# A mixture-of-experts router whose token places are made one expert at a time, tokens on partitions, with two matmuls for the ranks

### What is the reference?

```python
logits = xf @ router_w.T                      # N = 8192 tokens, E = 8 experts
topw, topi = jax.lax.top_k(jax.nn.softmax(logits, axis=-1), 2)
topw = topw / (topw.sum(-1, keepdims=True) + 1e-06)
order = jnp.lexsort((-fw, fe))                # by expert, then by falling weight
rank = jnp.arange(N * K) - starts[se]
keep = rank < capacity                        # capacity = 1280 tokens of each expert
eo = silu(x[kept] @ wg[e]) * (x[kept] @ wu[e]) @ wd[e]      # F = 1024
out = xf*0 .at[st].add(eo * weight * keep)
```

### What was edited?

Places are no longer made for all experts at once with an expert on partitions. After the threshold is found, it is spread to all partitions (`thr_all`, with the high half from a float32 matmul in the sixth round and the low half from one in the tenth). For one expert at a time, `keep_marks` compares that expert's column of `wT` (128 x 64) with the threshold, `rank` on PE multiplies the two 128 x 64 marks by `rank_w` (ranks within a tile) and by `ones_sq` (totals of a tile), and `find_places` on DVE makes one short scan of the totals and five small operations. Expert 0 goes through it in `route`, expert 1 after the first list, and expert e+2 in the down stage of expert e. The last of these, for a ninth expert, is made and never used. `route` on POOL takes over the multiplication of `ex` by the reciprocal sum. The maxima stand earlier in the rounds, and the one-hot `first_v` on ACT one place earlier among the weight splits.

```diff
+ranks = t3[:, :, :].rearrange("p t e -> p (t e)")[:, 0:2 * NT]
+places = t3[:, :, :].rearrange("p t e -> p (t e)")[:, 2 * NT:4 * NT]
+RANKS_AT, TOTALS_AT = slice(P, 2 * P), slice(2 * P, 3 * P)
...
+SHADOW = ((5, 6), (7, 8), (9, 10), (11, 12), (13,))
...
+    for k in range(CUTS):
+        gs.mark(pool.memset(enough_t[:, k:k + 1], float(C) - (0 if k < BY_DVE else N / 2)))
+    gs.mark(pool.memset(thr_all[:, E:], 0))
+    gs.mark(pool.memset(w_all[:, 4 * P:], 0.0))
+    gs.step(pool.memset(rank_w[:, :], -1.0))
+    gs.step(pool.affine_select(out=rank_w[:, :], in_=rank_w[:, :], compare_op=ALU.is_gt, fill=0.0, base=0,
+                               pattern=[[-1, P]], channel_multiplier=1))
+    gs.step(pool.affine_select(out=rank_w[:, :], in_=rank_w[:, :], compare_op=ALU.not_equal, fill=ASIDE, base=0,
+                               pattern=[[-1, P]], channel_multiplier=1))
...
+    def route(S):
+        for h in range(2):
+            ex, m4 = route_part(t1, h), route_part(v4, h)
+            pool.wait_ge(S.cent_ready, 2 * h + 2)
+            pool.tensor_tensor(ex, ex, bc(m4, 2, E), mult).then_inc(S.ex_ready, 1)
     def list_piece(S, n, i):
...
+        route(S)
         for j in range(RING):
...
-            if k == 2:
+            if k == 1:
...
-            ch.step(dve.reciprocal(m4, m4))
-            ch.mark(dve.tensor_tensor(second, second, bc(m2, 2, E), ALU.is_equal))
-            ch.step(dve.tensor_tensor(ex, ex, bc(m4, 2, E), mult))
+            dve.reciprocal(m4, m4).then_inc(S.cent_ready, 1)
+            ch.wait()
+            ch.step(dve.tensor_tensor(second, second, bc(m2, 2, E), ALU.is_equal))
...
+            dve.wait_ge(S.ex_ready, 2 * h + 2)
...
+        def amax_part(n):
+            if S.scaled:
+                return
+            if n < 12:
+                ch.mark(weight_amax(S, n // 4, 0, n % 4))
+            elif n == 12:
+                ch.wait()
+                dve.tensor_reduce(am[:, :], am4[:, :, :], AX.X, ALU.max).then_inc(S.amax_ready, 1)
+            else:
+                weight_top(S, 0)
...
         if not S.scaled:
...
+        for n in range(2):
+            amax_part(n)
...
-        def amax_part(n):
-            if not S.scaled and n < 12:
-                ch.mark(weight_amax(S, n // 4, 0, n % 4))
         for r in range(ROUNDS):
...
             if r == 0:
-                ch.mark(dve.tensor_copy(wS[:, :], bank[3][:, :]))
+                amax_part(2)
             if r >= 3:
-                amax_part(r - 3)
+                amax_part(r)
...
             if r < ROUNDS - 1:
...
-        ch.mark(dve.tensor_scalar(thr_i[:, 0:1], thr_f[:, :], float(LOWS), None, mult))
...
         for r in range(ROUNDS, 2 * ROUNDS):
...
-            for n in range(2):
-                amax_part(2 + 2 * (r - ROUNDS) + n)
-            digit_of(r)
+            for n in SHADOW[r - ROUNDS]:
+                amax_part(n)
             if r < 2 * ROUNDS - 1:
+                digit_of(r)
...
-        ch.step(dve.scalar_tensor_tensor(thr_i[:, 1:2], digit[:, :], 1.0, cand[:, CUTS:], mult, add))
-        ch.step(dve.tensor_tensor(thr_i[:, 0:1], thr_i[:, 0:1], thr_i[:, 1:2], ALU.bitwise_or))
-        if not S.scaled:
-            dve.tensor_reduce(am[:, :], am4[:, :, :], AX.X, ALU.max).then_inc(S.amax_ready, 1)
-        thr = thr_i[:, 0:1].bitcast(f32)
-        ch.mark(dve.tensor_scalar(kT[:, :], wS[:, :], thr, None, ALU.is_gt))
-        ch.step(dve.tensor_scalar(rT[:, :], wS[:, :], thr, None, ALU.is_equal))
-        dve.tensor_tensor_scan(wS[:, :], kT[:, :], kT[:, :], 0.0, add, ALU.max).then_inc(S.ranked, 1)
-        dve.tensor_tensor_scan(ties[:, :], rT[:, :], rT[:, :], 0.0, add, ALU.max).then_inc(S.ranked, 1)
-        if not S.scaled:
-            weight_top(S, 0)
-        dve.wait_ge(S.offset_ready, 1)
-        ch.step(dve.tensor_scalar(tot[:, 0:1], bank[4][:, 0:1], HALF, None, add))
-        ch.mark(dve.scalar_tensor_tensor(kT[:, :], wS[:, :], tot[:, 0:1], kT[:, :], add, mult))
-        dve.wait_ge(S.offset_ready, 2)
-        ch.step(dve.tensor_scalar(tot[:, 1:2], bank[2][:, 0:1], HALF, None, add))
-        ch.step(dve.scalar_tensor_tensor(rT[:, :], ties[:, :], tot[:, 1:2], rT[:, :], add, mult))
-        dve.tensor_tensor(rT[:, :], rT[:, :], kT[:, :], add).then_inc(S.ranked, 1)
+        ch.mark(dve.tensor_copy(thr_hi[:, :], bank[5][:, 0:E]))
+        dve.wait_ge(S.counted, 4 * ROUNDS)
+        ch.step(dve.tensor_tensor(over[:, :].rearrange("p (e k) -> p e k", e=E),
+                                  bank[2][:, 0:CUTS * E].rearrange("p (k e) -> p e k", e=E),
+                                  bc(enough_t[:, :], 1, E), ALU.is_ge))
+        ch.step(dve.tensor_reduce(digits[:, :], over[:, :].rearrange("p (e k) -> p e k", e=E), AX.X, add))
+        ch.step(dve.scalar_tensor_tensor(thr_lo[:, :], digits[:, :], 1.0, bank[3][:, 0:E], mult, add))
+        ch.step(dve.tensor_tensor(thr_all[:, 0:E], thr_hi[:, :], thr_lo[:, :], ALU.bitwise_or))
+        keep_marks(S, ch, 0)
...
-        dve.wait_ge(S.route_turned, 2)
-        positions(ch, 0, 1)
-    def positions(ch, e, n):
-        t = t2[:, :, :].rearrange("p t e -> p (t e)")[:, 0:n * NT].rearrange("p (e t) -> p e t", t=NT)
-        p = pos_b[:, e:e + n, :]
-        back = bank[5][:, :].rearrange("p (t e) -> p e t", e=E)[:, e:e + n]
-        ch.step(dve.tensor_scalar(t, back, 1.0 / P, ROUND, mult, add))
-        ch.step(dve.tensor_scalar(p, t, ROUND, float(P), sub, mult))
-        for twin in range(2):
-            ch.mark(dve.scalar_tensor_tensor(pos_a[:, e:e + n, :, twin], back, HALF, p, add, sub))
-        ch.wait()
+        find_places(S, ch, 0)
+    def keep_marks(S, ch, n):
+        if isinstance(n, int):
+            w, thr = w_tiles[:, :, :, n], thr_all[:, n:n + 1].bitcast(f32)
+        else:
+            w, thr = w_beyond[:, :, :, bass.ds(n - 1, 1)][:, :, :, 0], thr_n[:, :]
+            ch.step(dve.tensor_copy(thr, thr_all[:, bass.ds(n, 1)].bitcast(f32)))
+        for m, which in enumerate((ALU.is_gt, ALU.is_equal)):
+            i = dve.tensor_scalar(kept[:, m].rearrange("p (c g) -> p c g", g=G4), w, thr, None, which)
+        i.then_inc(S.kept_ready, 1)
+    def find_places(S, ch, n):
+        dve.wait_ge(S.ranks_ready, n + 1)
+        totals = bank[6][:, TOTALS_AT]
+        ch.step(dve.tensor_tensor_scan(ranks, totals, kept[:, :, :].rearrange("p m t -> p (m t)"), 0.0, add, ALU.max))
+        ch.step(dve.scalar_tensor_tensor(places, bank[6][:, RANKS_AT], HALF - ASIDE, ranks, add, add))
+        ch.step(dve.tensor_tensor(back, places[:, 0:NT], places[:, NT:], ALU.max))
+        ch.step(dve.tensor_scalar(high_part, back, 1.0 / P, ROUND, mult, add))
+        ch.step(dve.tensor_scalar(pos_b[:, :], high_part, ROUND, float(P), sub, mult))
+        ch.step(dve.scalar_tensor_tensor(pos_a[:, :, :], bc(back, 2, 2), HALF, bc(pos_b[:, :], 2, 2), add, sub))
     def list_piece(S, n, i):
...
-        pa, pb = col(pos_a[:, :, at, :], n)[:, 0], col(pos_b[:, :, at], n)[:, 0]
+        pa, pb = pos_a[:, at, :], pos_b[:, at]
...
         if not last:
+            keep_marks(S, ch, e + 2)
...
+            find_places(S, ch, e + 2)
             for k in range(4):
...
-        positions(ch, 1, E - 1)
+        keep_marks(S, ch, 1)
...
+        find_places(S, ch, 1)
...
         for k in range(4):
...
         with dve.Fori(0, E - 1) as e:
-            ch.enter(e, 3 + 1 + 2 + (0 if S.scaled else 12 + 1 + 4))
+            ch.enter(e, 3 + 1 + 2 + 1 + 6 + (0 if S.scaled else 12 + 1 + 4))
...
             for k in order:
...
+            if r == ROUNDS:
+                pe.matmul(bank[5][:, 0:E], thr_f[0:E, :].to_broadcast([E, P]), ident[0:E, 0:E], start=True, stop=True)
+            if r == 2 * ROUNDS - 1:
+                pe.matmul(bank[3][:, 0:E], cand[0:E, CUTS:].to_broadcast([E, P]), ident[0:E, 0:E], start=True, stop=True)
...
-        if not S.scaled:
-            weight_turn(S, 0)
-        pe.wait_ge(S.ranked, 1)
-        pe.matmul(bank[4][:, 0:1], before_e[:, :], wS[:, 4 * P - 1:4 * P], start=True,
-                  stop=True).then_inc(S.offset_ready, 1)
-        pe.matmul(bank[2][:, 0:1], same_e[:, :], wS[:, 4 * P - 1:4 * P], start=True, stop=False)
-        pe.wait_ge(S.ranked, 2)
-        pe.matmul(bank[2][:, 0:1], before_e[:, :], ties[:, 4 * P - 1:4 * P], start=False,
-                  stop=True).then_inc(S.offset_ready, 1)
+            if not S.scaled and r == 2 * ROUNDS - 2:
+                weight_turn(S, 0)
         if not S.scaled:
...
-        pe.wait_ge(S.ranked, 3)
-        for g in range(G4):
-            last = pe.transpose(back[:, g], rT[:, g * P:(g + 1) * P], ident[:, :])
-        last.then_inc(S.route_turned, 1)
+        rank(S, 0)
+    def rank(S, n):
+        pe.wait_ge(S.kept_ready, n + 1)
+        marks = kept[:, :, :].rearrange("p m t -> p (m t)")
+        pe.matmul(bank[6][:, RANKS_AT], rank_w[:, :], marks, start=True, stop=True)
+        pe.matmul(bank[6][:, TOTALS_AT], ones_sq[:, :], marks, start=True, stop=True).then_inc(S.ranks_ready, 1)
```

(28 more changed lines are left out.)

34 lines of the change are left out of this document (15 added, 19 removed).

### What did one profiled run look like?

One profiled execution on the slowest core, in us unless ns is written; L12 is line 12 of the kernel. 1 busy time (PEld: TensorE's weight loads), 2 busy tenths in 40 slices (PEclk: granted clock), 3 DMA queues, 4 the chain that ended last, 5 costly groups with the idle time before them and its releaser, 6 DMA issues.

```text
span 1728.8 us, 36052 instructions
## 1 busy us (share of the span) xinstructions
PE 1577.8 (91%) x12957; PEld 1098.3 (64%) x12957; DVE 1095.6 (63%) x2267; ACT 843.9 (49%) x1368; POOL 740.7 (43%) x612
## 2 busy tenths in 40 slices
PE   5659999999999999986899855999999999999997
PEld 4535758485757667564788743575848576766756
DVE  8898484847576665526898887737464555546351
ACT  5644454444444444526776664544444454444452
POOL 7403524343443425036676740453434344342503
PEclk9999999999999999997999855999999999999999
DMA  8755716262543435037786560561525243342502
GB/s 272 256 159 130 142 41 133 62 132 55 114 73 96 81 88 90 8 38 196 164 160 155 184 191 4 129 137 50 117 74 115 64 101 71 94 81 84 87 6 31
DMA packets 277626, 184.31 MB, mean 107 GB/s; under 512 B 176426, under 2 KB 264244, under 8 KB 277556
## 3 DMA queue, kind: packets, MB, share of 16 engines
q1 hardware_dynamic: 246836, 140.76, 30.3%
q0 software_dynamic: 30720, 42.62, 16.4%
HBM read 91.04 MB, written 55.06 MB: 85 GB/s over the span
## 4 chain that ended last, share of the span: by engine, by line
PE 79%; DVE 8%; ACT 4%; issue 3%; DMA 3%; POOL 2%; SPq 0%; DVEq 0%; POOLq 0%; ACTq 0%
PE bank L1699 48%; PE bank L1711 24%; PE bank L1678 1%; PE bank L1646 1%; ACT xt L771 1%; DMA w_u<-rows 1%; PE bank L1752 1%; PE bank L1764 1%; PE bank L1588 1%; DVE xn L1065 1%; DVE bank L345 1%; POOL rows L531 1%; DVE xn L1184 1%; ACT xn L891 1%; DVE hot_a L1290 0%
## 5 line engine op out<-in xcount | busy, mean ns | idle before, releaser
L1312 DVE SCALAR_TENSOR_TENSOR unit_buf<-bank,sc_cur,xn 128x512 f32<-128x512 f32 (+1 forms) x384 | 253.9, 661 | 365.9 <-PE bank L1699 344.1
L1699 PE MATMUL bank<-xT,rows 128*128 128x512 f16 (+1 forms) x2304 | 477.7, 343 | 1.2 <-DVE w_u L1044 1.0
L1699 PE MATMUL bank<-xT,w_u 128*128 128x512 f16 (+1 forms) x2304 | 478.0, 344 | 0.0
L822 ACT ACTIVATE xn<-bank,sc_cur 128x512 f32<-128x512 f32 (+1 forms) x384 | 236.0, 615 | 398.4 <-PE bank L1699 382.1
L1711 PE MATMUL bank<-w_d,xs 128*128 128x256 f16 x3840 | 421.8, 273 | 0.0
L1711 PEld LDWEIGHTS bank<-w_d,xs 128*128 128x128 f16 x3840 | 375.7, 98 | 46.9
L1699 PEld LDWEIGHTS bank<-xT,w_u 128*128 128x128 f16 x2304 | 225.4, 98 | 190.0
L1699 PEld LDWEIGHTS bank<-xT,rows 128*128 128x128 f16 x2304 | 216.2, 97 | 162.9 <-DVE w_u L1044 2.0
L470 POOL DMA_INDIRECT gat<-rows_d,id_next x160 | 168.4, 1053 | 292.5 <-issue 231.4
L1318 DVE TENSOR_TENSOR xs<-unit_buf,xs 128x512 f16<-128x512 f32 (+1 forms) x384 | 228.1, 594 | 1.6
L828 ACT ACTIVATE xs<-unit_buf 128x512 f16<-128x512 f32 (+1 forms) x384 | 211.8, 551 | 31.3 <-DVE unit_buf L1312 31.2
(11 more groups left out here) (240 smaller groups left out, 1609.8 us busy)
## 6 DMA issues: line engine op xcount, KB each, us to landing
rows_d<-rows SPq DMA_DIRECT2D x32, 512.0 KB, 4.2
raw_gu<-in_L_ffn_wg SPq DMA_DIRECT2D x16, 1024.0 KB, 6.4
raw_gu<-in_L_ffn_wu SPq DMA_DIRECT2D x16, 1024.0 KB, 8.7
raw_d<-in_L_ffn_wd SPq DMA_DIRECT2D x16, 1024.0 KB, 5.5
x_d<-xs SPq DMA_DIRECT2D x1, 8192.0 KB, 33.0
out_x<-xs SPq DMA_DIRECT2D x16, 512.0 KB, 3.7
xs<-in_L_attn_x SPq DMA_DIRECT2D x7, 1024.0 KB, 7.4
xs<-x_d SPq DMA_DIRECT2D x6, 1024.0 KB, 6.5
```

Of the source, the lines that this page charges most:

```text
L822: act.activation(act_s[:, u % 2, 0:w], bank[u % 2][:, 0:w], ACT.Silu, scale=sc_cur[:, 3:4]).then_inc(S.s_ready, 1)
L1312: dve.scalar_tensor_tensor(h32[:, u % HB, 0:w], bank[2 + u % 2][:, 0:w], sc_cur[:, 4:5], act_s[:, u % 2, 0:w], mult, mult).then_inc(S.h32_ ...
L1699: mm = pe.matmul(bank[2 * m + u % 2][:, 0:wide(u)], wgu[m][:, w, k, f * P:(f + 1) * P], xT[:, a * KD + k, SPAN[c]], start=(j == 0 and k == ...
```

### What were the times without the change?

| | |
|---|---|
| time, median of 3 runs | 1730.11 us (1729.46 to 1730.87) |
| the profiled execution: its time | 1730.63 us |
| the profiled execution: its span | 1728.8 us |
| PE busy | 1577.8 us, 91% of the span |
| DVE busy | 1095.6 us, 63% |
| ACT busy | 843.9 us, 49% |
| POOL busy | 740.7 us, 43% |
| mean granted TensorE clock | 0.962 |

### Faster or slower?

Change in run time: -0.53%.

| | before | after |
|---|---|---|
| median, us | 1730.49 (1729.46 to 1732.07, 4 runs) | 1721.24 (1720.53 to 1722.2, 4 runs) |
| ratio | | 0.9947, 95% interval 0.9936 to 0.9959 |
| profiled execution, its time and span | 1730.63 and 1728.8 | 1722.2 and 1720.5 |

What follows compares the result with a forecast made beforehand. PE's matmuls bound the experts; small dependent pieces fill the rest. Gains of 5.65 us in a and 5.2 in b, together 10.9, less 1.8 in the down stages, give 9.1: 1730.11 to 1721.0 us, 8-in-10 range 1718.8 to 1724.3.

Steps and rivals of the forecast that it cites:

- signs of being wrong: Wrong if PE waits before ranks, DVE waits for POOL at `wT`, gather-to-first-unit grows, or b's round exceeds 3.1 us.
- tail of a, of b: Last threshold count to expert 0's first one-hot: 8.73 to 4.0 us in a, 8.49 to 3.6 in b.
- top two, both ffns: POOL takes over DVE's multiplication: 0.4 us gained on the first part, 0.2 on the second, together 0.65 per ffn.
- maxima, rounds and spread, a: Threshold rounds of a: moved maxima gain 0.3 + 0.15 us, spread matmuls lose 0.2, a removed operation gains 0.05.
- rounds and spread, b: Threshold rounds of b: spread matmuls lose 0.4 us, one removed single-column operation gains 0.05.
- list read to first unit, both: Around the first list: PE spins about 1.25 us later, absorbed by its second-block wait; cost 0, bounds 0 and 0.5 per ffn.
- rank pairs, 14: Two 128-column matmuls behind the second down block, fourteen times: 0.13 us a pair, 1.8 lost in all, bounds 0.8 and 3.1.
- Spread matmuls: Two float32 matmuls before the sixth and tenth counts: 0.2 us each unless maxima cover it; bounds nothing and 0.5.
- The rival that they drain PE: Rank pairs cost PE its pipelining, some 0.3 us at each of fourteen places: 2.4 us more, 1723.5; chance 0.08.
- Marks in time: Down stages: DVE's marks ready 2.1 us before PE needs them; rival: PE waits 2.4 us in a's seven, 1738, chance 0.04.
- POOL blocked: Rival in the top two: DVE's L1159 holds POOL off 0.6 us; 1.0 us over both ffns, 1722.0; chance 0.12.
- Cold first units: Rival: later spin leaves first units at the lower clock, 1.6 us per ffn, 1724.2; chance 0.08.

Runs made afterwards that it cites:

- its experiment: Changed kernel with the last round's spread matmul behind the count matmul, with its own count for DVE: 1721.17 us, ratio 0.9944 against the kernel before.

### Why was the prediction right, step by step?

The forecast was 1721.0, and 1721.24 came out. The mechanisms were those forecast, and no rival took place at its forecast size. Two of the signs of being wrong that the prediction named did come in small: DVE waits 0.20 us for POOL at `wT`, and the stretch from list to first unit grew by 0.12 and 0.13. That the medians agree to 0.24 us is better than the terms do, and partly luck: single terms are off by up to 0.3, and executions of one kernel differ by more. The terms, in us gained, from the two profiled executions up to the last down stage:

| term | forecast | measured |
|---|---|---|
| tail of a, of b | 4.7, 4.9 | 4.69, 4.75 |
| top two, both ffns | 1.3 | 1.58 |
| maxima, rounds and spread, a | 0.3 | 0.44 |
| an earlier start | not in it | 0.2 |
| rounds and spread, b | -0.35 | -0.22 |
| from a's last expert to b's top two | not in it | -0.21 |
| list read to first unit, both | 0 | -0.25 |
| rank pairs, 14 | -1.8 | -1.7 |
| transposes in a's first expert | not in it | -0.9 |
| **sum** | **9.1** | **8.4** |

The three terms that were not in the forecast are scatter between executions. The start: DVE's first work on x waits for its transfer, which came 0.2 us earlier (DVE goes on at 6.29 instead of 6.48); in the other runs, which all have the same start of the program, the top two of a begin anywhere from 63.33 to 64.94 us. The stretch between the ffns and the transposes are told above. Without the three the sum is 9.3.

- *Places of expert 0.* As worked out, to 0.04 in a and 0.14 in b. There the operations up to the marks took 1.36 us (put: 1.3), the two matmuls 0.49 up to DVE's scan (0.5), and the scan with the five others 1.89 (1.8).
- *Top two.* Under-sized: 0.78 in a and 0.80 in b instead of 0.65, in a 0.47 and 0.31 for the parts. The first part loses 0.20 to POOL (1.04 and not 0.92 us); the second gains more than a third of the first, since POOL's 128 x 128 takes 0.40. Undoing it showed the same 0.78 to 0.81.
- *Spread matmuls.* 0.59 us long; put at 0.2 each. The last one costs 0.14 in both ffns, as its experiment shows. The one in the sixth round shows in b, where that round takes 0.15 more (from the fifth count to the sixth 4.45 instead of 4.37, with the 0.07 of the removed operation taken off), and not in a, where two maxima cover it (2.64 us from the masks to the count, before and after).
- *Pairs.* 0.11 to 0.12 each, forecast 0.13; leaving them out and doubling them gave 0.11 per pair both times. The rival that they drain PE is refuted.
- *Between list and first unit.* Put at 0, with a bound of 0.5; 0.12 and 0.13 was lost. The step in doubt is that PE's wait for the second block takes up the late spin. It does so to about 0.1 for a spin of up to 4.8 us; in four of twenty spins, of 5.0 us and more, it did not, and up to 0.7 was lost.
- *Marks in time.* Right, with the 2.1 us of room that the forecast had. Behind the scales they cost 29 us, not the 17 of the rival: it had the wait about right (2.4 us put, 2.55 to 3.03 measured), but not the clock that falls behind it (5.0 us in the trace). The kernel with late marks is slower than before, by 1.2%.
- *POOL blocked.* Not so, here as in the earlier trace rows: it starts 0.16 us behind DVE's L1185 and needs 0.12 more than put, where a block was to delay its start by 0.6.
- *Cold first units.* Not with 12 dummy matmuls; with four they cost 1.9 us per ffn, where 1.6 had been put.
